# Attention context products in 128-column pieces, with values and context moved twice a batch

**Trace summary.** The page is one execution under the profiler, slowest core; times in us unless marked ns, Lnnn a source line. Parts: engine busy times, 40 slices in busy tenths (PEclk is TensorE's granted clock), DMA queues, the critical chain, the costliest instruction groups (busy, mean ns, idle before and its releaser), DMA issues. The chain is left out here.

```text
span 6108.2 us, 99141 instructions
## 1 busy us (share of the span) xinstructions
PE 5579.7 (91%) x28129; PEld 3857.1 (63%) x28129; DVE 2847.1 (47%) x5633; ACT 2624.6 (43%) x4228; POOL 1647.3 (27%) x1446
## 2 busy tenths in 40 slices
PE   5553999999999999999997778999999999999999
PEld 3443555555555555555554666888888888888888
DVE  3432444444444444444443674545554555555555
ACT  0111555555555555555554113434343434344434
POOL 0002333333333333333332122222222222222222
PEclk7776999999999999999998668999999999999999
DMA  4445888888888888888886333333333333333333
GB/s 123 158 169 180 238 237 243 240 240 239 242 240 241 244 240 243 239 242 240 242 242 198 115 110 129 107 120 108 119 104 122 104 124 105 124 107 121 106 121 109
DMA packets 789700, 1065.24 MB, mean 174 GB/s; under 512 B 59070, under 2 KB 642655, under 8 KB 789178
## 3 DMA queue, kind: packets, MB, share of 16 engines
q1 hardware_dynamic: 789130, 1060.61, 56.3%
q10 hardware_dynamic: 176, 0.20, 0.0%
HBM read 680.17 MB, written 380.42 MB: 174 GB/s over the span
## 5 line engine op out<-in xcount | busy, mean ns | idle before, releaser
L838 DVE CUSTOM_DVE_ANT_0 at_scores<-at_bS,at_CS 128x512 f32<-128x512 f32 x1030 | 711.5, 692 | 1485.3 <-PE at_bS L896 1440.4
L794 ACT ACTIVATE at_probs<-at_scores,at_negmax 128x512 f32<-128x512 f32 x1030 | 743.4, 722 | 1229.4 <-DVE at_negmax L838 1225.2
L937 PE MATMUL at_bX<-at_probsT,at_val 128*32 128x512 f32 (+1 forms) x2048 | 1066.5, 602 | 0.0
L1398 POOL TENSOR_TENSOR ex_wlo<-ex_raw,ex_whi 128x768 fp32r<-128x768 f32 x266 | 493.2, 1855 | 1693.5 <-ACT ex_whi L1425 1693.5
L1441 ACT ACTIVATE ex_hidhi<-ex_hid 128x512 fp32r<-128x512 f32 x528 | 333.9, 632 | 1072.1 <-DVE ex_hid L1462 1029.6
L1456 DVE SCALAR_TENSOR_TENSOR ex_gated<-ex_pu,ex_raw,ex_silu 128x512 f32<-128x512 f32 x528 | 396.6, 751 | 721.8 <-ACT ex_silu L1437 547.9
L767 POOL TENSOR_TENSOR at_tri_val<-at_tri,at_genC 128x384 f32<-128x384 f32 x260 | 216.2, 832 | 1739.4 <-DVE at_genC L827 1739.2
L1502 PE MATMUL ex_po<-ex_whi,ex_hidhi 128*128 128x256 f32 x2112 | 610.4, 289 | 24.6 <-DVE ex_hidlo L1465 22.2
L905 PE MATMUL at_bT<-at_ident,at_probs 128*128 128x128 f32 x4112 | 619.9, 273 | 3.6 <-ACT at_probsT L802 3.6
L802 ACT ACTIVATE at_probsT<-at_bT 128x512 f32<-128x512 f32 x1028 | 599.1, 583 | 0.0
L1502 PE MATMUL ex_po<-ex_wlo,ex_hidhi 128*128 128x256 f32 x2112 | 598.8, 284 | 0.0
(11 more groups left out here) (194 smaller groups left out, 8984.8 us busy)
## 6 DMA issues: line engine op xcount, KB each, us to landing
ex_share<-wT SPq DMA_DIRECT2D x267, 512.0 KB, 4.3
scrC<-at_genC SPq DMA_DIRECT2D x260, 512.0 KB, 4.4
scrP<-at_genP SPq DMA_DIRECT2D x260, 512.0 KB, 4.4
ex_raw<-in_wexp SPq DMA_DIRECT2D x267, 385.0 KB, 3.1
at_CS<-scrC SPq DMA_DIRECT2D x518, 160.0 KB, 3.5
at_PS<-scrP SPq DMA_DIRECT2D x518, 160.0 KB, 3.9
at_CS<-scrC SPq DMA_DIRECT2D x259, 256.0 KB, 4.4
at_PS<-scrP SPq DMA_DIRECT2D x259, 256.0 KB, 4.3
```

The lines of the kernel that those rows point to most:

```text
L794: nc.scalar.activation(probs[t % 2][:, :], scores[t % 2][:, :], ACT.Exp, bias=negmax[:, qb:qb + 1], scale=-1.0).then_inc(exped, 1)
L838: nc.vector.tensor_tensor_reduce(out=scores[t % 2][:, :], in0=b_S[t % 2][:, :], in1=CS[n % NB][:, qb, :], scale=-SCALE, scalar=BIG, op0=AL ...
L937: nc.tensor.matmul(b_X[u][32 * h:32 * h + rows, :], val[u][:, kb, DKS * h:DKS * h + rows], probsT[h][:, kb, :], start=kb == 0, stop=kb == ...
L1398: nc.gpsimd.tensor_tensor(w_lo[j][:, :], raw[j][:, 0:WCOLS], w_hi[j][:, :].bitcast(F32), ALU.subtract).then_inc(w_split, 1)
```

**Starting point.**

| | us |
|---|---|
| time before, median of 3 (6096.3 to 6109.4) | 6108.85 |
| the profiled execution's own time | 6109.98 |
| its span | 6108.2 |
| PE busy (share of the span) | 5579.7 (91%) |
| PEld, weight loads (overlap PE) | 3857.1 (63%) |
| DVE busy | 2847.1 (47%) |
| ACT busy | 2624.6 (43%) |
| POOL busy | 1647.3 (27%) |

**Reference program.**

```python
rel = jnp.arange(t)[None, :] - jnp.arange(t)[:, None]
rel_pos = jnp.clip(rel + ATT_SPAN, 0, 2 * ATT_SPAN - 1)
p2c_pos = jnp.clip(-rel + ATT_SPAN, 0, 2 * ATT_SPAN - 1)
scores = jnp.einsum('bhqd,bhkd->bhqk', Q, K) * scale
c2p = jnp.einsum('bhqd,shd->bhqs', Q, pos_key) * scale
c2p = jnp.take_along_axis(c2p, rel_pos[None, None, :, :], axis=-1)
p2c = jnp.einsum('bhkd,shd->bhks', K, pos_query) * scale
p2c = jnp.swapaxes(jnp.take_along_axis(p2c, p2c_pos[None, None, :, :], axis=-1), -1, -2)
probs = jax.nn.softmax(scores + c2p + p2c, axis=-1)
ctx = jnp.einsum('bhqk,bhkd->bhqd', probs, V)
```

**Patch.** The context product of a step is four matmuls of 128 query columns instead of one of 512; piece `qb` writes rows 32*`qb` onward of `b_X`, with the heads of a pair side by side in the columns. Values are loaded and context is stored for four pairs at once, twice a batch; the context's copy takes 128 x 256 instead of 49 x 512 elements. The middle rows of a table (blocks 1 and 2) are read by one transfer of 128 rows with windows of 384 columns, instead of two of 64 rows with windows of 320. The loops of the engines are given the hint for a back edge.

```diff
         st = [sb(f"at_st{u}", [P, 2, T], F32R) for u in range(SLOTS // 2)]
         tab = sb("at_tab", [P, PAIRS, 2, S], F32R)
-        val = [sb(f"at_val{u}", [P, TT, 2 * DKS]) for u in range(2)]
+        val = [sb(f"at_val{u}", [P, PAIRS // 2, TT, 2 * DKS]) for u in range(2)]
         genC = [sb(f"at_genC{i}", [P, TT, S]) for i in range(NB)]
         genP = [sb(f"at_genP{i}", [P, TT, S]) for i in range(NB)]
         CS = [sb(f"at_CS{i}", [P, TT, T]) for i in range(NB)]
...
         probs = [sb(f"at_probs{i}", [P, T]) for i in range(2)]
         probsT = [sb(f"at_probsT{i}", [P, TT, T]) for i in range(2)]
         negmax = sb("at_negmax", [P, TT])
-        cx = [sb(f"at_cx{u}", [32 + DKS, T]) for u in range(2)]
+        cx = [sb(f"at_cx{u}", [P, H // 2, P]) for u in range(2)]
         b_C, b_P = ps("at_bC"), ps("at_bP")
         b_S = [ps(f"at_bS{i}") for i in range(2)]
         b_T = [ps(f"at_bT{i}") for i in range(2)]
...
         settled = sem("at_settled")
-        PIECES = 3
-        STORES = 2
+        PIECES = 2
+        STORES = TT
         block = ctx.enter_context(nc.Block())
+
+        def turns(eng):
+
+            return nc.Fori(0, TURNS, engines=[eng.engine], hint_back_edge=True)
         def rows_of(n, count=64):
...
                              d["stack"][bass.ds((it * H + n) % (B * H), 1)].squeeze(0).rearrange("z r t -> r z t"))\
                     .then_inc(head_in[n % SLOTS], 16)
-            def load_vals(b, pair):
-
-                u = pair % 2
-                sp.dma_start(val[u][:, :, :].rearrange("p t e -> p (t e)"),
-                             d["vals"][bass.ds(b, 1)].squeeze(0)[:, pair % PAIRS]).then_inc(val_in[u], 16)
+            def load_vals(b, u):
+
+                sp.dma_start(val[u][:, :, :, :].rearrange("p g t e -> p g (t e)"),
+                             d["vals"][bass.ds(b, 1)].squeeze(0)[:, u * PAIRS // 2:(u + 1) * PAIRS // 2])\
+                    .then_inc(val_in[u], 16)
             def write(it, n):
...
                     sp.wait_ge(written[k][i], dma_at(use(it, n, NB) + 1))
                     a = d[t][i, P - k:P - k + size]
-                    for half in range(2):
-                        r = 64 * half
-                        b = dst[i][r:r + 64, :, :]
-                        sp.dma_start(bass.AP(b.tensor, b.offset + T + r, [list(b.ap[0]), [T + P, 2], [1, HALF]]),
-                                     bass.AP(a.tensor, a.offset + P * PITCH + r * PITCH,
-                                             [[PITCH - 1, 64], [P * PITCH, 2], [1, HALF]]))\
-                            .then_inc(sheared[k][i], 16)
-
                     b = dst[i][:, :, :]
+                    sp.dma_start(bass.AP(b.tensor, b.offset + T, [list(b.ap[0]), [T + P, 2], [1, WIN]]),
+                                 bass.AP(a.tensor, a.offset + P * PITCH, [[PITCH - 1, P], [P * PITCH, 2], [1, WIN]]))\
+                        .then_inc(sheared[k][i], 16)
+
                     sp.dma_start(bass.AP(b.tensor, b.offset, [list(b.ap[0]), [3 * T + 2 * P, 2], [1, EDGE]]),
                                  bass.AP(a.tensor, a.offset + P,
                                          [[PITCH - 1, P], [3 * P * PITCH - P, 2], [1, EDGE]]))\
                         .then_inc(sheared[k][i], 16)
-            def store(b, pair):
-                u = pair % 2
-                for j in range(2):
-                    sp.dma_start(d["ctxd"][bass.ds(b * H + 2 * pair + j, 1)].squeeze(0),
-                                 cx[u][32 * j:32 * j + DKS, :]).then_inc(ctx_out[u], 16)
+            def store(b, u):
+                for qb in range(TT):
+                    sp.dma_start(d["ctxd"][bass.ds(b * H + u * H // 2, H // 2), :, qb * P:(qb + 1) * P]
+                                 .rearrange("h r q -> r h q"),
+                                 cx[u][32 * qb:32 * qb + DKS, :, :]).then_inc(ctx_out[u], 16)
             for n in range(LOAD):
                 load_head(0, n)
...
                 write(0, n)
             for n in range(SHEAR):
                 shear(0, n)
-            with sp.Fori(0, TURNS) as it:
+            with turns(sp) as it:
                 for n in range(H):
                     sp.wait_ge(scored, at(it * TILES + TT * (n + 1)))
                     load_head(it, n + LOAD)
                     shear(it, n + SHEAR)
                     write(it, n + AHEAD)
-                    if n % 2:
-
-
-                        pair = n // 2
-                        sp.wait_ge(paired, at(it * PAIRS + pair))
-                        if pair:
-                            store(it, pair - 1)
-                        else:
-                            store((it + TURNS - 1) % TURNS, PAIRS - 1)
-                        if pair:
-                            load_vals((it + (pair + 1) // PAIRS) % TURNS, pair + 1)
-                        else:
-                            load_vals(it, 1)
+                    if n == 3:
+
+
+                        sp.wait_ge(paired, at(it * PAIRS))
+                        store((it + TURNS - 1) % TURNS, 1)
+                        load_vals(it, 1)
+                    if n == 11:
+                        sp.wait_ge(paired, at(it * PAIRS + PAIRS // 2))
+                        store(it, 0)
+                        load_vals((it + 1) % TURNS, 0)
             sp.wait_ge(paired, at(TURNS * PAIRS))
-            store(TURNS - 1, PAIRS - 1)
+            store(TURNS - 1, 1)
             for n in range(SLOTS):
                 sp.wait_ge(head_in[n], dma_at(use(TURNS, n, SLOTS) + (n < LOAD)))
             for n in range(NB):
...
                     sp.wait_ge(sheared[k][n], dma_at(PIECES * (use(TURNS, n, NB) + (n < SHEAR))))
                     sp.wait_ge(written[k][n], dma_at(use(TURNS, n, NB) + (n < AHEAD)))
             for u in range(2):
-                sp.wait_ge(val_in[u], dma_at(TURNS * PAIRS // 2 + 1 - u))
-                sp.wait_ge(ctx_out[u], dma_at(STORES * (TURNS * PAIRS // 2 + u)))
+                sp.wait_ge(val_in[u], dma_at(TURNS + 1 - u))
+                sp.wait_ge(ctx_out[u], dma_at(STORES * (TURNS + u)))
         @block.gpsimd
         def _(pool):
...
             for cs in range(NB):
                 nc.gpsimd.memset(CS[cs][:, :, :], 0.0)
                 nc.gpsimd.memset(PS[cs][:, :, :], 0.0)
-            nc.gpsimd.memset(cx[0][:, :], 0.0)
-            nc.gpsimd.memset(cx[1][:, :], 0.0).then_inc(zeroed, 1)
+            nc.gpsimd.memset(cx[0][:, :, :], 0.0)
+            nc.gpsimd.memset(cx[1][:, :, :], 0.0).then_inc(zeroed, 1)
             pool.wait_ge(consts, 16 * 2)
             def fix(it, n):
...
             for n in range(AHEAD):
                 fix(0, n)
-            with pool.Fori(0, TURNS) as it:
+            with turns(pool) as it:
                 for n in range(H):
                     fix(it, n + AHEAD)
...
                     p_copy(*before[t])
                 if t >= 2:
                     copy(0, t - 2)
-            with act.Fori(0, TURNS) as it:
+            with turns(act) as it:
                 for k, t, tr, g, half in steps():
                     exp(it, t)
                     if half is not None:
...
                 bias(0, t)
                 if t in before:
                     c_copy(*before[t])
-            with dve.Fori(0, TURNS) as it:
+            with turns(dve) as it:
                 for k, t, tr, g, half in steps():
                     bias(it, t)
                     if half is not None:
...
                     if k % (2 * TT) == 2 * TT - 1:
                         pair = k // (2 * TT)
-                        u = pair % 2
+                        u, g = pair // (PAIRS // 2), pair % (PAIRS // 2)
                         dve.wait_ge(summed, at(it * TILES + k + 1))
-                        dve.wait_ge(ctx_out[u], dma_at(STORES * (it * (PAIRS // 2) + pair // 2 + u)))
-                        nc.vector.tensor_copy(cx[u][:, :], b_X[u][0:32 + DKS, :]).then_inc(paired, 1)
+                        if g == 0:
+                            dve.wait_ge(ctx_out[u], dma_at(STORES * (it + u)))
+                        nc.vector.tensor_copy(cx[u][:, 2 * g:2 * g + 2, :], b_X[pair % 2][:, 0:2 * P]
+                                              .rearrange("p (h q) -> p h q", h=2)).then_inc(paired, 1)
         @block.tensor
         def _(pe):
...
                     generate(*before[t])
                 if t >= 2:
                     turn(0, t - 2)
-            with pe.Fori(0, TURNS) as it:
+            with turns(pe) as it:
                 for k, t, tr, g, half in steps():
                     score(it, t)
                     turn(it, tr)
...
                     if kb == 0:
                         pe.wait_ge(copied, at(it * TILES + k + TT))
                     pair = n // 2
-                    u = pair % 2
+                    u, g = pair // (PAIRS // 2), pair % (PAIRS // 2)
                     if k % (2 * TT) == 0:
                         pe.wait_ge(paired, at(it * PAIRS + pair - 1))
```

(12 more changed lines are left out.)

**After the run.** The changed kernel takes 6252.39 us (median of four executions, 6174.43 to 6313.47) against 6105.85 us before (6096.3 to 6109.4), 2.4% more by these medians. This ratio rests on the two faster executions, of 6174.43 and 6229.48 us, and the profile shown is of the one of 6313.47 us; the mean granted clock of the three was 0.846, 0.832 and 0.809, against 0.943 in the profile before.

The account below looks back on a forecast made before the run. TensorE was taken to bound attention at 2.62 us a step; with it cut to 2.31 us, DMA would bind at 2.38 us, saving 0.24 x 1024 = 246 us: forecast 5870 us, range 5770 to 6080.

Parts of the forecast that it names:

- the moves of values and context: In attention: fewer value loads and context stores were called small, with no time put on them in the sum.
- The product: Context product in attention: neighbouring pieces overlap, a piece's two passes don't; about five passes, 0.67 us instead of 0.98 us.
- The way named to the other side: Context product: pieces stream one after another, 0.08 us more a step, 6190 us; chance of slower 0.19.
- DMA as the next bound: Attention step after the change: 2.26 us of DMA, 2.38 us with 95% of the time usable, against 2.31 us on TensorE.
- the price of the larger reads: Middle rows of the tables: 128 KB a head more, some 5%, taking DMA from 2.15 to 2.26 us a step.
- The sum without the stores: Attention: a step from 2.62 to 2.38 us, 246 us saved over 1024 steps, 5870 us in all.
- The loop's back edge: Turn of the loop in attention: called small, since TensorE idles only about 28 us in 2700.

**Why the prediction was wrong.**

The forecast was 5870 us, range 5770 to 6080, with a chance of 0.76 for faster. The kernel took 6252.39 us against 6105.85 us before: a ratio of 1.016 as given with the result, 1.024 by these medians.

**The main cause: four context stores hold the one queue that issues all transfers.** A store moves 17 rows of 8 x 512 bytes. Four of them in a row, with the value load behind them, held the sync queue for about 13 us twice a batch; in the last 10 us of the one read closely the DMA engines together were busy 0.08 of the time. Heads and tables came late, TensorE waited a few us, and its granted clock fell from 2.4 to 1.2 GHz, mostly for tens of us each time: 0.71 of full on average from 700 to 3000 us, where it had been 1.00. With nothing changed but the shape of the stores (16 rows each, the four seventeenth rows by a store of their own) the kernel took 5951.86 us against 6172.91 us before the change on the same chip, a ratio of 0.9647 instead of 1.016. With the stores as they are but one issued per head, 6027.1 us against 6115.02 us, it was 0.9842.

The trace shows that little more than one DMA engine works while a store of 17 rows is on its way (0.08, where one of 16 would be 0.06), and that stores of 16 rows issue in 0.66 us instead of 2.92. The Trainium skill ("DMA: Bandwidth & Descriptors", Why a DMA increments its semaphore by 16 and not by 1) says that a transfer is spread over as many engines, up to 16, as divide the outermost size of both sides; for 17 that is one engine, and for 16 it is 16. The trace agrees, with the 0.08 and the two issue times.

**The step that failed** is the one that put the moves of values and context at nothing ("fewer value loads and context stores are small"). Their bytes are few: 272 KB of context every eight heads. But a count of stores and bytes does not tell how long a transfer takes to issue, nor what stands behind it. The kernel before already stored 17 rows at a time, in 17 runs of 2 KB, and its trace showed them issuing in 0.29 us (median); the change made 136 runs of 512 bytes of each, four in a row, and a store then took a median of 2.92 us to issue.

**What an idle TensorE costs was left out.** The sum priced waits by their length. From 700 to 3000 us the long waits for transfers add up to only about 100 us, but in the same 2300 us the clock was low for about 1350 us, and a step then takes about 3.3 us instead of 2.0. In the kernel before, TensorE never waited for a transfer in that stretch, and its clock dipped only twice, for about 3.5 us after 1.6 us of idle time at the turn of the loop. The Trainium skill ("TensorE: Matmul & The Clock Gate", HAM oscillation) describes this: a kernel whose TensorE waits for DMA again and again starts again each time at the lower clock. The trace agrees that waits for transfers bring the lower clock: 24 of 26 falls came within 25 us of a hold of the queue.

**The product: right in kind, too careful in size.** The forecast was that the pieces overlap in part and take as long as five passes of 128 columns, 0.67 us instead of 0.98. Measured at the full clock: 0.35 us for all eight passes. The way named to the other side, pieces that stream one after another (6190 us), gave a time near the measured one by luck, for its reason did not happen.

**DMA as the next bound: borne out in part; the price of the larger reads: not seen.** The forecast put DMA at 2.26 us a step with 5% more bytes, and the step at 2.38 us. With the store reshaped as above, DMA takes 2.11 us of a step of 2.43 us; with the middle rows read by two smaller transfers as well, it moved 5% fewer bytes and took 2.16 us. So the larger reads cost no DMA time that shows. Undoing them alone in the changed kernel gave 6338.04 us against 6172.91 us, 1.027 by the medians, where the changed kernel has 1.024: whether they help was not shown either.

**The sum without the stores came close, in part by luck.** The forecast is 5870 / 6105.85 = 0.961 of the time before, and with the reshaped store 0.965 is measured. But the forecast meant a steady step with TensorE waiting for DMA at the full clock. What ran is a mix: at the full clock (about 1400 of 2300 us) a step took about 1.95 us with the DMA engines busy 0.93 of the time, and at half the clock, for most of the rest, about 3.2 us with them busy 0.75. A product that was faster than forecast and a clock that was slower (0.82 on average) nearly cancelled.

**The low clock comes after waits; how long it lasts is open.** The pieces do not bring it by themselves: the same pieces ran at 1.00 in stretches between holds, 92 matmul records in 10 us, and with the reshaped store the average rose from 0.71 to 0.82. It did not return to 1.00. TensorE still waited 32 us in 2300 us for tables, and the clock fell again after such waits, of about 1 to 3 us. But after the change the low clock lasted 10 to 130 us each time, with TensorE busy throughout most of it; before, it lasted about 3.5 us after a like pause. No run tells whether the pieces draw it out. What the kernel would take at an unbroken 1.00 was not tried.

**The loop's back edge** was forecast to be small. TensorE's idle time at the turn of the loop was some 8 us in 2300 us before the change, which bears that out; no run isolated the hint.

**What to carry to other kernels.**

When a transfer's shape changes, look at its outermost size and its number of runs, not only at its bytes: 17 rows went out at the pace of one DMA engine, and where one queue issues everything, its backlog is everyone's wait; cutting off the odd row was worth 5% here (1.016 to 0.965). Before speeding up an engine that hardly ever waits, ask what it will wait for next, since a wait of 1 to 3 us in the changed kernel mostly cost tens of us at half the clock. Small products whose outputs lie in different 32-column groups do overlap, even in fp32 with two passes.

**What was not expected of the hardware.**

- Issuing blocks: a store of 136 runs on one engine is issued in as little as 0.27 us when alone and in about 2.9 us behind another, and a load of 0.35 us that follows took up to 6.4 us.
- At the lower clock a fully busy TensorE is not raised at once: from 2040 to 2150 us of the changed kernel it was busy 10.00 us in every 10 and stayed at 0.50, where the kernel before was back at 1.00 after about 3.5 us. The reason is open.
- Eight fp32 passes of 128 columns in four column groups took 0.35 us, 0.044 us a pass, where four transposes of 128 columns one after another took 0.53 us, 0.133 us each.
- A read of 128 rows with 20% longer runs took no more DMA time than two of 64 rows (2.11 to 2.13 us of DMA a step in four kernels, against 2.13 to 2.16 in three, all transfers together).
